# Loop's rotary steps from one projection, with the sine part exchanged between partitions by transfers

## The diff under test

In the loop a rotary step is now one work: one projection into bank 0, which the rotary steps of the loop keep to themselves. VectorE multiplies it by the sine into RA in SBUF and, in place, by the cosine. Two transfers copy RA to RSW with neighbouring partitions exchanged; three slots later VectorE subtracts RSW from the bank into the buffer that the rounding reads. For this the rows of the weights and of the tables are interleaved so that partners lie on neighbouring partitions. All other works take turns in banks 1 to 3. The rounding and the stacking move to later slots, and the issuing engine goes slot by slot. The first pair, ahead of the loop, keeps its two projections per step; only its block of the weights is stored in both orders, and the roundings of weights need one instruction each instead of two.

```diff
-WORK_BANKS, FIRST_WORK_BANKS = 4, 3
-HIGH_LAG = 2
-WB = P + HD
-WCOLS = PAIRS * WB
+WORK_BANKS, RING_BANKS = 4, 3
+SWAP_LAG = 3
+HIGH_LAG = SWAP_LAG + 1
+FIRST_COLS = 2 * P
+WCOLS = (PAIRS + 1) * P
...
-ROPE_SLOTS = (0, 3, 9, 13, 15, 19, 21, 23)
+FIRST_ROPE_SLOTS = (0, 4, 8, 11, 14, 17, 21, 24)
+ROPE_SLOTS = (-3, 1, 5, 10, 14, 17, 21, 24)
+ROPE_AT = {pair * SLOTS + at: (k, pair + 1) for pair in range(PAIRS - 1)
+           for k, at in enumerate(ROPE_SLOTS if pair else FIRST_ROPE_SLOTS)}
+STACK_SLOTS = (17, 29, 37, 39)
...
+    return ROPE_AT.get(w - lag)
...
-    for swapped in range(2):
-        if rope_of_slot(w, swapped):
-            k, pair = rope_of_slot(w, swapped)
-            second.append(("rope", 2 * k + swapped, 2 * pair))
+    if rope_of_slot(w, 0):
+        k, pair = rope_of_slot(w, 0)
+        second.append(("rope", k, 2 * pair))
...
-RING = [0] + [1 + (len(PROLOGUE) + j) % FIRST_WORK_BANKS for j in range(FIRST_WORK_BANKS)]
...
-BANKS = [1 + n % FIRST_WORK_BANKS if n < len(PROLOGUE) else RING[(n - len(PROLOGUE)) % WORK_BANKS]
-         for *_, n in ALL_WORKS]
+BANKS, _ring = [], 0
+for _kind, _a, _e, _ in ALL_WORKS:
+    if _kind == "rope" and _e:
+        BANKS.append(0)
+    else:
+        BANKS.append(1 + _ring % RING_BANKS)
+        _ring += 1
...
+        RA = sb("RA", [P, CH])
+        RSW = sb("RSW", [P, CH])
+        WQH = sb("WQH", [P, WCOLS], F16)
+        WQL = sb("WQL", [P, WCOLS], F16)
+        WKH = sb("WKH", [P, WCOLS], F16)
+        WKL = sb("WKL", [P, WCOLS], F16)
...
+                return (rope_summed, (e // 2 - 1) * ROPES + a + 1) if e else (rope_product, a + 1)
...
-            for i in range(PAIRS):
-                more = i + 1 < PAIRS
-                mrow(2 * i, 3)
-                mrow(2 * i + 1, 0)
-                mrow(2 * i + 1, 1)
-                if more:
-                    stack(i + 1, 0, 0)
-                mrow(2 * i + 1, 2)
-                mrow(2 * i + 1, 3)
-                if more:
-                    stack(i + 1, 0, 1)
-                    mrow(2 * i + 2, 0)
-                    mrow(2 * i + 2, 1)
-                    stack(i + 1, 1, 0)
-                    mrow(2 * i + 2, 2)
-                    stack(i + 1, 1, 1)
+            def exchange(k, pair_):
+
+                m = (pair_ - 1) * ROPES + k
+                sp.wait_ge(rope_halves, m + 1)
+                for row in range(2):
+                    sp.dma_start(RSW[row:P:2, :], RA[1 - row:P:2, :]).then_inc(halves_exchanged, 16)
+
+            def slot(w):
+
+                first, second = WORKS[w]
+                for kind, a, e, _ in second:
+                    if kind == "mrow":
+                        mrow(e, a)
+                    elif kind == "rope":
+                        exchange(a, e // 2)
+                pair_, at = divmod(w, SLOTS)
+                if pair_ + 1 < PAIRS and at in STACK_SLOTS:
+                    stack(pair_ + 1, *divmod(STACK_SLOTS.index(at), 2))
+
+            for w in range(TOTAL):
+                slot(w)
...
-                    at = (2 * block_ + swapped) * P
+                    at = (block_ + 1 if block_ else swapped) * P
...
-                    rope(*ROPE_PARTS[a // 2], n, e // 2, a % 2)
+                    rope(*ROPE_PARTS[a], n, e // 2)
...
-            def rotate(c, k, pair_, swapped, bank, rb=RB):
-
-                cs, m = slice(c * CH, (c + 1) * CH), pair_ * ROPES + k
-                n = 2 * m + swapped
+            def rotate_first(c, k, swapped, bank):
+
+                cs, n = slice(c * CH, (c + 1) * CH), 2 * k + swapped
                 v.wait_ge(rope_ready, n + 1)
                 if n < 2 * NCH:
                     v.wait_ge(t_in[k // 2], 32)
                 if swapped:
                     v.tensor_tensor(WK[:, bank, :], WK[:, bank, :], SIN[:, cs], ALU.mult).then_inc(rope_swapped, 1)
-                    v.wait_ge(rope_swapped, m + 1)
+                    v.wait_ge(rope_swapped, k + 1)
                     v.wait_ge(rope_product, n)
-                    v.tensor_tensor(rb[:, k % RB_BUFS, :], WK[:, bank, :], rb[:, k % RB_BUFS, :], ALU.add)\
+                    v.tensor_tensor(RB0[:, k % RB_BUFS, :], WK[:, bank, :], RB0[:, k % RB_BUFS, :], ALU.add)\
                         .then_inc(rope_product, 1)
                 else:
-                    if m >= RB_BUFS:
-                        v.wait_ge(low_ready, m - (RB_BUFS - 1))
-                    v.tensor_tensor(rb[:, k % RB_BUFS, :], WK[:, bank, :], COS[:, cs], ALU.mult).then_inc(rope_product, 1)
+                    if k >= RB_BUFS:
+                        v.wait_ge(low_ready, k - (RB_BUFS - 1))
+                    v.tensor_tensor(RB0[:, k % RB_BUFS, :], WK[:, bank, :], COS[:, cs], ALU.mult).then_inc(rope_product, 1)
+
+            def rotate(k, pair_, bank):
+
+                c, m = ROPE_PARTS[k][1], (pair_ - 1) * ROPES + k
+                cs = slice(c * CH, (c + 1) * CH)
+                v.wait_ge(rope_ready, 2 * ROPES + m + 1)
+                v.tensor_tensor(RA[:, :], WK[:, bank, :], SIN[:, cs], ALU.mult).then_inc(rope_halves, 1)
+                v.wait_ge(rope_halves, m + 1)
+                v.tensor_tensor(WK[:, bank, :], WK[:, bank, :], COS[:, cs], ALU.mult).then_inc(rope_scaled, 1)
+
+            def add_halves(k, pair_, bank):
+
+                m = (pair_ - 1) * ROPES + k
+                rb = RB0 if pair_ == 1 else RB
+                v.wait_ge(rope_scaled, m + 1)
+                v.wait_ge(low_ready, m + ROPES - (RB_BUFS - 1))
+                v.wait_ge(halves_exchanged, 32 * (m + 1))
+                v.tensor_tensor(rb[:, k % RB_BUFS, :], WK[:, bank, :], RSW[:, :], ALU.subtract).then_inc(rope_summed, 1)
...
+                if rope_of_slot(w, SWAP_LAG):
+                    add_halves(*rope_of_slot(w, SWAP_LAG), 0)
...
-                act.wait_ge(rope_product, 2 * (pair_ * ROPES + k) + 2)
+                act.wait_ge(*((rope_summed, (pair_ - 1) * ROPES + k + 1) if pair_ else (rope_product, 2 * k + 2)))
...
-                    for s in range(2):
-                        last = act.activation(rounded_rows(hi, 1, PAIRS, s), raw_rows(raw, 1, PAIRS, s), ACT.Copy,
-                                              scale=IV[:, 6 + k:7 + k])
-                    last.then_inc(w_rounded, 1)
+                    act.activation(other_blocks(hi), other_blocks(raw), ACT.Copy, scale=IV[:, 6 + k:7 + k])\
+                        .then_inc(w_rounded, 1)
                 for n, (k, raw) in enumerate(((1, WKU), (0, WQ))):
                     act.wait_ge(w_rounded, n + 1)
-                    act.activation(raw[:, WB:], raw[:, WB:], ACT.Copy, scale=IV[:, 6 + k:7 + k]).then_inc(w_high, 1)
+                    act.activation(other_blocks(raw), other_blocks(raw), ACT.Copy, scale=IV[:, 6 + k:7 + k]).then_inc(w_high, 1)
...
                 pool.wait_ge(w_high, done)
-                for s in range(2):
-                    last = pool.tensor_tensor(rounded_rows(lo, 1, PAIRS, s), raw_rows(raw, 1, PAIRS, s),
-                                              rounded_rows(hi, 1, PAIRS, s), ALU.subtract)
-                last.then_inc(w_low, 1)
+                pool.tensor_tensor(other_blocks(lo), other_blocks(raw), other_blocks(hi), ALU.subtract).then_inc(w_low, 1)
...
-    return np.concatenate([cos] * 4), np.concatenate([-sin, sin, -sin, sin])
+    return np.tile(np.repeat(cos, 2, 0), (2, 1)), np.tile(np.stack([-sin, sin], 1).reshape(HD, S), (2, 1))
...
-        first, second = (w.reshape(H, 2, HD // 2, -1)[:, j] for j in range(2))
-        return np.concatenate([first, second, first], 1).reshape(WCOLS, -1).T
+        turned = w.reshape(H, 2, HD // 2, -1).transpose(0, 2, 1, 3)
+        plain, swapped = (a.reshape(H * HD, -1) for a in (turned, turned[:, :, ::-1]))
+        return np.concatenate([plain[:P], swapped[:P], plain[P:]]).T
```

More of the change, by code:

```diff
@@ L252, in build @@
         G32 = XN[:, 0:PAIRS, :].rearrange("p t d -> p (t d)")
-        LAST_BANKS = [WK[:, bank, :] for bank in BANKS[-4:]]
+        LAST_BANKS = [WK[:, bank, :] for bank in [0] + BANKS[-3:]]
         E4 = (ST[:, 0, :], ST[:, 1, :], LAST_BANKS[0], LAST_BANKS[2])
@@ L291, in build @@
         rope_product, rope_swapped = sem("rope_product"), sem("rope_swapped")
+        rope_halves, rope_scaled, rope_summed = sem("rope_halves"), sem("rope_scaled"), sem("rope_summed")
+        halves_exchanged = sem("halves_exchanged")
         high_ready, low_ready = sem("high_ready"), sem("low_ready")
@@ L318, in build, with other_blocks @@
         block = ctx.enter_context(nc.Block())
[L320 to L327, removed]
         def first_block(w):
-            return w[:, 0:WB]
+            return w[:, 0:FIRST_COLS]
+        def other_blocks(w):
+            return w[:, FIRST_COLS:]
         def bank_of(n):
@@ L355, in bank_read @@
             if kind == "rope":
-                return rope_product, e // 2 * (2 * ROPES) + a + 1
+                return (rope_summed, (e // 2 - 1) * ROPES + a + 1) if e else (rope_product, a + 1)
             if kind == "max":
@@ L384, in _ @@
```

(25 more changed lines are left out.)

## The program it belongs to

```
def _rotate_half(x):
    d = x.shape[-1] // 2
    return jnp.concatenate([-x[..., d:], x[..., :d]], axis=-1)
...
q = jnp.einsum('bsd,qd->bsq', x, wq).reshape(B, S, H, D).transpose(0, 2, 1, 3)
kv_latent = jnp.einsum('bsd,ld->bsl', x, w_kv_down)
k = jnp.einsum('bsl,ql->bsq', kv_latent, w_k_up).reshape(B, S, H, D).transpose(0, 2, 1, 3)
v = jnp.einsum('bsl,ql->bsq', kv_latent, w_v_up).reshape(B, S, H, D).transpose(0, 2, 1, 3)
...
q = q * cos + _rotate_half(q) * sin
k = k * cos + _rotate_half(k) * sin
scores = jnp.einsum('bhsd,bhtd->bhst', q, k) / jnp.sqrt(jnp.float32(D))
scores = scores + causal[None, None]
probs = jax.nn.softmax(scores.astype(jnp.float32), axis=-1).astype(q.dtype)
out = jnp.einsum('bhst,bhtd->bhsd', probs, v)
```

## The kernel as it stood

| what | before |
| --- | --- |
| profiled execution, us | 804.16 |
| its span, us | 802.4 |
| TensorE matmul busy, us (share) | 760.3 (95%) |
| VectorE busy, us (share) | 663.1 (83%) |
| GpSimd busy, us (share) | 618.6 (77%) |
| ScalarE busy, us (share) | 493.7 (62%) |
| chain that ended last | TensorE 70%, VectorE 20% |

### One profiled run, no edit

How to read it: one execution, slowest core, us unless ns; L and a number is a source line. 1 busy time by engine, 2 the same in 40 slices (tenths; PEclk the granted TensorE clock), 3 DMA queues, 4 the chain that set the end, 5 groups by cost and what they waited for, 6 DMA issues and landing times.

```text
span 802.4 us, 24533 instructions
## 1 busy us (share of the span) xinstructions
PE 760.3 (95%) x9962; PEld 503.7 (63%) x9962; DVE 663.1 (83%) x1620; ACT 493.7 (62%) x857; POOL 618.6 (77%) x521
## 2 busy tenths in 40 slices
PE   4678999999999999999999999999999999999877
PEld 2334666766676667666776667666766667676534
DVE  7959898888988899888878897989888987774684
ACT  6755666566666667566656665666656566666654
POOL 1176989789987989798878988798979988988200
PEclk9959999999999999999999999999999999999999
DMA  8351011301031011301120102201130113000224
GB/s 247 88 123 36 2 41 42 81 2 42 9 72 44 6 37 42 80 2 42 42 63 19 41 2 57 66 3 41 42 81 3 41 41 81 2 3 2 55 52 105
DMA packets 25808, 37.70 MB, mean 47 GB/s; under 512 B 5472, under 2 KB 11232, under 8 KB 25696
## 3 DMA queue, kind: packets, MB, share of 16 engines
q1 hardware_dynamic: 25696, 36.13, 18.8%
HBM read 6.69 MB, written 1.05 MB: 10 GB/s over the span
## 4 chain that ended last, share of the span: by engine, by line
PE 70%; DVE 20%; issue 5%; ACT 4%; POOL 1%; DMA 0%; ACTq 0%; DVEq 0%; POOLq 0%
PE ST L614 12%; PE ST L615 12%; PE WK L592 11%; PE OO L634 7%; PE OO L636 7%; PE OO L632 7%; DVE MP L1102 5%; DVE WK L1098 2%; DVE WK L1151 2%; DVE XN L1154 2%; DVE XN L1159 1%; PE ST L618 1%; PE WK L644 1%; PE WK L580 1%; PE WK L582 1%
## 5 line engine op out<-in xcount | busy, mean ns | idle before, releaser
L1404 ACT ACTIVATE PR<-ST,SX 128x512 f32<-128x512 f32 (+3 forms) x640 | 378.3, 620 | 207.3 <-PE ST L615 129.2
L1593 POOL TENSOR_TENSOR PL<-PR 128x1024 f16<-128x1024 f32 x192 | 362.4, 1896 | 66.7 <-ACT PR L1404 66.0
L1102 DVE TENSOR_REDUCE MP<-WK 128x1 f32<-128x512 f32 x384 | 259.9, 685 | 63.1 <-PE WK L592 61.4
L632 PE MATMUL OO<-LS,PR 128*128 128x65 f16 x2176 | 230.6, 192 | 0.4 <-POOL PL L1598 0.2
L634 PE MATMUL OO<-LS,PR 128*128 128x64 f16 x2176 | 230.2, 193 | 0.0
L636 PE MATMUL OO<-LS,PL 128*128 128x65 f16 x2176 | 229.7, 192 | 0.0
L614 PE MATMUL ST<-QS,KK 128*128 128x512 f16 (+3 forms) x640 | 222.4, 348 | 2.2 <-ACT PR L1404 0.3
L592 PE MATMUL WK<-KK,QS 128*128 128x512 f16 (+3 forms) x640 | 222.6, 351 | 1.8 <-DVE MP L1102 1.1
L615 PE MATMUL ST<-QM,KL 65*128 65x512 f16 (+3 forms) x640 | 223.5, 349 | 0.0
L632 PEld LDWEIGHTS OO<-LS,PR 128*128 128x128 bf16 x2176 | 201.7, 97 | 27.7 <-POOL PL L1598 0.6
L634 PEld LDWEIGHTS OO<-LS,PR 128*128 128x128 bf16 x2176 | 200.1, 97 | 23.1
(11 more groups left out here) (257 smaller groups left out, 886.8 us busy)
## 6 DMA issues: line engine op xcount, KB each, us to landing
KK<-SG SPq DMA_DIRECT2D x62, 128.0 KB, 2.4
QS<-SG SPq DMA_DIRECT2D x60, 128.0 KB, 2.3
QM<-SG SPq DMA_DIRECT2D x30, 128.0 KB, 2.4
KL<-SG SPq DMA_DIRECT2D x30, 128.0 KB, 2.3
SG<-COS SPq DMA_DIRECT2D x16, 128.0 KB, 2.3
X<-x SPq DMA_DIRECT2D x4, 256.0 KB, 4.2
COS<-cosT SPq DMA_DIRECT2D x2, 512.0 KB, 7.0
SIN<-sinT SPq DMA_DIRECT2D x2, 512.0 KB, 10.7
```

Of the source, the lines that this page charges most:

```text
L632: pe.matmul(o, PH[:, b, j, ts], LS[:, k0 + j, 0:L + 1], start=(k0 + j + t == 0), stop=False, skip_group_check=True)
L1102: v.tensor_reduce(best, WK[:, bank_of(n), 0:w], AX.X, ALU.max).then_inc(piece_done, 1)
L1404: act.activation(PR[:, g % PBUF, j, n0:CH], ST[:, scores_bank(g, j), n0:CH], ACT.Exp, scale=SX[:, min(g // (2 * UNITS), 1):min(g // (2 * U ...
L1593: pool.tensor_tensor(PL[:, b, :, :], PR[:, b, :, :], PH[:, b, :, :], ALU.subtract).then_inc(low_probs, 2)
```

## Forecast, written ahead of the run

The prediction took TensorE to bound the loop (85.72 of 86 us busy). From 804 us it took 30 for the matmuls and 1.5 for the start, and added 12 for waits: about 784 us, between 774 and 799.

## Measured

The kernel now needs 0.91% more time.

The kernel after the change takes 812.50 us (median of six, 810.42 to 814.85) against 805.11 us for the kernel before in the same series: a ratio of 1.0091, 95% interval 1.0069 to 1.0113. The forecast was 784 us.

What follows compares the result with a forecast made beforehand.

Steps and rivals of the forecast that it cites:

- the exchange: Rotary steps: two 128 KB transfers landing in about 2.4 us, hidden behind three slots of about 2.05 us.
- The saving: Rotary steps of seven pairs: 140 second-projection matmuls gone at 0.215 us each, about 30 us off TensorE.
- The allowance for waits: Loop: TensorE waits for busy VectorE and GpSimd, three maxima banks and the one rotary bank; 12 us added.
- VectorE's load: Loop: at about 82 us per pair VectorE would be over 89% busy.
- The start: Ahead of the loop: single wider roundings of the weights may give 1 to 2 us.
- The way to the other side: Loop: 56 steps each hold TensorE 0.7 us, 39 us against 30 saved, giving 813 us; slower by over 0.3%: 0.09.

Runs made afterwards that it cites:

- this run: Against the kernel after: cosine product put into the SBUF buffer where the sum is formed, freeing the rotary bank earlier; 830.46 us, ratio 1.0309 to the kernel before.

## Afterwards

### Why the prediction was wrong

**The main cause, and the step that failed.** The prediction put the exchange (the two transfers that swap neighbouring partitions of VectorE's sine product) at nothing: two 128 KB transfers land in about 2.4 us and three slots of about 2 us lie between, so it should be hidden. For the subtraction that is so: VectorE waited 0.4 us in all for exchanged halves. But the queue's wait for the sine product and the two issues behind it stand ahead of the stacking transfers in the one issuing queue, those that bring rounded queries and keys to where the scores read them. At the end of the second pair the group that the next rounding waits for was first issued 2.3 us ahead of the pair's last normalisation, and 7.4 us ahead with the exchange left out; 1.2 us of the difference are the two issues, the rest is the queue's wait. ScalarE's first rounding of the next pair overwrites what these transfers read, so it waited for that group (11.3 us in six waits), and the exponentials, which the scores and sums need, waited behind that rounding. With that one rounding moved two slots later the kernel took 797.2 us instead of 812.5, a ratio of 0.9904 (0.9882 to 0.9925) to the kernel before: **15.3 us, more than the whole 7.4 us by which the change made the kernel slower.** In the profiled executions 11.7 us of that lie in the six places where the wait stood. With the exchange left out and the rounding where the change put it, the wait was gone too, and the time was 798.8 us. The prediction looked at when the transfer lands for its own reader and not at what it delays in its queue.

**The saving was counted rightly, and was no forecast of time.** The 140 matmuls did go, and at the pitch of 0.215 us they are 30 us. TensorE's busy time in the loop fell by 21.9 us. About 3.4 us of the difference went in a stretch at half clock (last section); the other 4.8 us were not traced. An estimate: a 512-column matmul is listed as 0.38 us and the next starts 0.21 us after it, so each stop leaves up to 0.17 us of busy time with no work under it, and TensorE's listed waits in the loop are 50 against 8 before, up to 7 us. Its idle time in the loop rose from 5.4 to 37.6 us. So the forecast's 30 us less and 12 us more became 21.9 us less and 32.2 us more, a loop 10.3 us longer.

**The allowance for waits was mis-sized.** The prediction put 12 us on waits for VectorE and the banks. TensorE's waits for VectorE in the loop were 30.6 us, against 2.5 us before, and another 6.4 us for ScalarE. With ScalarE's first rounding two slots later (the late rounding) 27.1 us for VectorE remained. 10.5 us of them are for the rotary bank, which is free only once the subtraction three slots later is done; the prediction named this wait. Nearly all the others are for maxima that VectorE had not done. That VectorE's passes are a part of the cause is shown: with the late rounding and one of the three passes of each rotary step (the cosine product) left out, the waits fell to 14.9 us and the time to 787.3 us, 10 us less. A table of the sixth pair follows, cut into stretches from one normalisation on VectorE to the next (differences of their start times, us), for the kernels before and after, with the late rounding, and with the cosine product left out as well. As VectorE's instructions make the cuts, a row does not hold the same matmuls in every column; the last three rows compare the whole pair.

| stretch up to the normalisation of | before | after | late rounding | late, no cosine product |
| --- | --- | --- | --- | --- |
| even head, chunk 1 | 6.24 | 6.98 | 5.58 | 4.86 |
| even head, chunk 2 | 8.11 | 8.67 | 8.67 | 7.94 |
| even head, chunk 3 | 11.73 | 11.22 | 11.22 | 11.30 |
| even head, chunk 4 | 17.68 | 16.79 | 16.79 | 16.79 |
| odd head, chunk 1 | 4.56 | 4.63 | 4.63 | 3.91 |
| odd head, chunk 2 | 10.22 | 9.32 | 9.32 | 9.37 |
| odd head, chunk 3 | 11.44 | 12.03 | 12.02 | 12.03 |
| odd head, chunk 4 | 15.87 | 16.56 | 16.57 | 16.57 |
| sum | 85.85 | 86.20 | 84.80 | 82.77 |
| TensorE busy in the pair | 85.57 | 82.05 | 81.79 | 81.40 |
| TensorE idle in the pair | 0.28 | 4.16 | 3.02 | 1.37 |

30 us over seven pairs are 4.3 us per pair; the late rounding leaves 1.0 us of it in this one, and TensorE's idle time takes most of the rest. In three short stretches (first, second and fifth row) the time falls when a pass of VectorE's is left out, 2.2 us per pair, and nowhere else. In the fifth VectorE was 98% busy before the change as after it, but TensorE was never idle in it either, so it doesn't show a loss by itself. The seventh and eighth rows grew by 0.6 and 0.7 us with TensorE never idle in them, before or after: the eighth now holds the three projection matmuls of the next pair's first step, and before the change none, which is work moved and not time lost. The prediction had worked out VectorE's load as a mean over a whole pair (89%), and no mean shows where TensorE has to stop for it.

**The start.** The loop began 3.9 us earlier in the profiled execution (64.1 us against 68.0), more than the 1.5 us forecast. Over all kernels with the new roundings the first normalisation came 3.5 to 7.6 us earlier than before, so a part of it varies from run to run; what the wider roundings give was not tried alone. Behind the loop the kernel took 1.6 us longer than before.

**The way to the other side.** The prediction's 813 us, in which each of the 56 steps holds TensorE for one pass of 0.7 us through the rotary bank or the three others, is near the measured time in part by luck. It priced these waits at 39 us. TensorE's waits for VectorE rose by 28.1 us, to 30.6, of which 11.0 us are for the rotary bank, and the loss that the moved rounding took away had no place in it.

**What stays open.** With one pass per step left out, 14.9 us of waits remain, 10.5 of them for the rotary bank. Whether releasing it earlier would give them back wasn't shown: with four banks shared, the subtraction one slot after its projection and the exchange left out, the kernel took 801.8 us against 798.8 with the rotary bank kept apart, and the waits came back under other names. How much of the remaining waits is VectorE's load and how much the banks is therefore not told apart.

### To carry to other kernels

A transfer is not hidden because it lands in time for its reader: look at what stands behind its issue and behind the wait in front of it in the same queue, and at which in-order engine waits for that. When work is taken off the engine that bounds a loop, look for the places where it will have to stop for the next engine; that engine's mean load over the loop does not show them. Judge a stretch by the idle time of the engine that bounds it: a stretch cut by another engine's instructions can grow or shrink because work moved over its ends. If the change turns out slower, try first to move the one waiting instruction: here that was worth twice the loss.

### What was not expected of the hardware

VectorE's `tensor_tensor` with both operands in SBUF took 1365 ns on average in the loop, where GpSimd is busy, against 682 ns with one operand in PSUM. At the end of the kernel, with GpSimd idle, an addition of the same size from two SBUF operands took 692 ns:

```profile
L1328 DVE TENSOR_TENSOR COS<-XN,PL 128x512 f32<-128x512 f32 x8 | 5.5, 692 | 0.3
```

The mean hides the spread (least, median and most ns), and one instance beside GpSimd shows where it comes from (start and duration in us):

```profile
L1183 DVE TENSOR_TENSOR XN<-XN,RSW x48: 679/1594/1919, 157.5 to 675.9; 128x512 f32<-128x512 f32 x48
...
156.91 4.19 POOL L1610 TENSOR_TENSOR PL<-PR 128x1024 f16<-128x1024 f32 x2 [1.68 <-ACT PR L1426]
...
157.51 1.84 DVE L1183 TENSOR_TENSOR XN<-XN,RSW 128x512 f32<-128x512 f32 x1
```

GpSimd's two instructions take 4.19 us here, and two of 1.89 us, their median in this run, would take 3.8. The Trainium skill's page "SBUF — State Buffer", section "SBUF: two separate sides", says where the two meet: VectorE with two SBUF inputs and GpSimd share a pair of ports, which one of them holds for a whole instruction. The run agrees, and adds the price: the 48 subtractions took 32.8 us more than with one operand in PSUM (65.5 and 32.7 us), and GpSimd's instructions for the low parts 20.0 us more over the whole run (372.9 + 186.1 against 361.2 + 177.8 us).

TensorE's granted clock fell once in the loop after the change, and not in the same stretch before it. Three windows of the kernel after; just before and in the first of them VectorE has two passes of 1.81 and 1.63 us besides its maxima:

```profile
132.00:136.00 4.00, 2.01 (x22) 1.04 (x18) 3.97 (x8) 1.58 (x3) 3.16 (x2) 0.96 0.02 4
136.00:140.00 4.00, 3.63 (x38) 2.81 (x39) 2.06 (x6) 0.69 (x1) 1.30 (x1) 0.50 0.00 0
140.00:144.00 4.00, 4.00 (x42) 2.54 (x41) 1.80 (x3) 1.37 (x2) 1.07 (x2) 0.68 0.00 0
```

TensorE was busy for 2.01 of 4 us, and then ran at the lower level (0.50, 1.2 GHz) for a window and partly so in the next: 4 x 0.04 + 4 x 0.50 + 4 x 0.32 = 3.4 us of full-rate work lost. It is a part of the first pair's last stretch between two normalisations, which grew from 18.68 to 23.08 us. The Trainium skill's page "TensorE: Matmul & The Clock Gate", section "A second HAM failure mode: psum-queue depth-cycling", lets the clock swing where short idle times between groups of matmuls are frequent. Here 33 us of idle time lie between 120 and 722 us, and the clock is 1.00 in every window of 86 us from 206 us on. Nor does the idle share of a few us tell when it falls: later TensorE was busy for less and the clock stayed,

```profile
336.00:340.00 4.00, 1.62 (x32) 1.30 (x32) 2.19 (x4) 2.90 (x6) 1.60 (x2) 1.00 0.64 148
340.00:344.00 4.00, 2.55 (x40) 1.81 (x39) 3.79 (x9) 1.03 (x2) 2.26 (x4) 1.00 0.19 68
```

and what sets the two places apart was not found.
